# Attention to experts: the order of the bias fold and the table, and who writes the padding rows

**Profile.** The page is one execution under the profiler, slowest core; times in us unless marked ns, Lnnn a source line. Parts: engine busy times, 40 slices in busy tenths (PEclk is TensorE's granted clock), DMA queues, the critical chain, the costliest instruction groups (busy, mean ns, idle before and its releaser), DMA issues. The chain is left out here.

```text
span 2639.6 us, 62820 instructions
## 1 busy us (share of the span) xinstructions
PE 2090.8 (79%) x17788; PEld 1338.7 (51%) x17788; DVE 1752.2 (66%) x5211; ACT 1459.1 (55%) x3386; POOL 1088.8 (41%) x1245
## 2 busy tenths in 40 slices
PE   2799999898999965999818998888888898269940
PEld 1355545554555535999704554544444554157730
DVE  3677777777777733555448878787877875335558
ACT  0366666665666641777503565655655556246644
POOL 1112434433444355777622123333333332456665
PEclk9899999999999975999958999999999999579975
DMA  6233223332223231222333433443333420323345
GB/s 151 58 97 81 71 71 94 88 99 72 71 83 90 53 97 43 69 68 69 72 96 92 105 91 94 108 110 96 87 91 102 113 78 23 107 74 88 87 131 174
DMA packets 212522, 233.89 MB, mean 89 GB/s; under 512 B 30572, under 2 KB 191916, under 8 KB 204012
## 3 DMA queue, kind: packets, MB, share of 16 engines
q1 hardware_dynamic: 192236, 193.55, 28.2%
q0 software_dynamic: 17792, 36.76, 4.4%
q10 hardware_dynamic: 2240, 0.44, 0.1%
HBM read 127.98 MB, written 103.72 MB: 88 GB/s over the span
## 5 line engine op out<-in xcount | busy, mean ns | idle before, releaser
L493 DVE TENSOR_REDUCE neg_max<-m_ps 128x1 f32<-128x384 f32 (+3 forms) x1408 | 861.5, 638 | 334.3 <-PE m_ps L218 321.4
L377 ACT ACTIVATE probs<-s_ps 128x1024 f32<-128x1024 f32 (+3 forms) x1024 | 693.3, 702 | 434.9 <-PE s_ps L180 426.8
L218 PE MATMUL m_ps<-k_stack,q_stack 128*128 128x128 bf16 (+3 forms) x2048 | 514.2, 306 | 0.0
L180 PE MATMUL s_ps<-q_stack,k_stack 128*128 128x512 bf16 (+3 forms) x2048 | 505.7, 302 | 0.0
L213 PE MATMUL m_ps<-causal_sb,ident_sb 128*128 128x128 bf16 (+2 forms) x1408 | 353.2, 251 | 165.8 <-DVE neg_max L493 104.6
L178 PE MATMUL s_ps<-ident_sb,causal_sb 128*128 128x128 bf16 x2048 | 410.4, 221 | 30.1 <-ACT probs L377 19.5
L196 PE MATMUL o_ps<-probs,v_aug 128*32 128x512 f32 (+3 forms) x4096 | 383.2, 446 | 0.5 <-issue 0.4
L1456 POOL DMA_INDIRECT token_out<-x_out,x_ids x278 | 298.4, 1074 | 154.7 <-issue 88.4
L1196 POOL DMA_INDIRECT sorted_in<-route_rows,route_row x256 | 255.9, 1000 | 195.5 <-DVE route_row L1041 112.6
L1390 ACT ACTIVATE x_hidden<-s_ps,x_tile 128x128 f32<-128x128 f32 x828 | 242.8, 366 | 123.8 <-PE s_ps L1357 85.9
L213 PEld LDWEIGHTS m_ps<-causal_sb,ident_sb 128*128 128x128 bf16 x1408 | 137.8, 98 | 313.9 <-DVE neg_max L493 239.4
(11 more groups left out here) (212 smaller groups left out, 2857.8 us busy)
## 6 DMA issues: line engine op xcount, KB each, us to landing
q_stack<-stack_dram SPq DMA_DIRECT2D x64, 512.0 KB
k_stack<-stack_dram SPq DMA_DIRECT2D x64, 512.0 KB
stack_dram<-part SPq DMA_DIRECT2D x64, 384.0 KB
x_rows<-sorted_in SPq DMA_DIRECT2D x278, 65.0 KB
stack_dram<-part SPq DMA_DIRECT2D x64, 256.0 KB
stack_dram<-part SPq DMA_DIRECT2D x64, 128.0 KB
route_shared<-token_out SPq DMA_DIRECT2D x16, 512.0 KB, 4.3
last_got_sb<-token_out SPq DMA_DIRECT2D x16, 512.0 KB, 4.1
```

Source lines behind the costliest of these rows:

```text
L180: last = mm(bank[:, 0:T - kt * P], A.k_stack[:, cur, half, pair, kt * P:(kt + 1) * P], A.q_stack[:, cur, pair, kt * P:T], start=False, sto ...
L218: last = mm(bank[:, h - h0, :], A.q_stack[:, nxt, pair, qt * P:(qt + 1) * P], A.k_stack[:, nxt, half, pair, 0:keys], start=False, stop=(h ...
L377: do(A.probs[:, g % 4, :, 0:T - kt * P], W.s_ps[:, 2 * (g % 2):2 * (g % 2) + 2, 0:T - kt * P], ACT.Exp, scale=SCALE).then_inc(A.probs_read ...
L493: v.tensor_reduce(A.neg_max[:, ph, qt, h0:h0 + heads], W.m_ps[:, g % 2, 0:heads * (qt + 1) * P].rearrange("p (h k) -> p h k", h=heads), AX ...
```

**Starting point.**

| | before |
|---|---|
| median of 3 runs | 2639.1 us (2636.69 to 2645.12) |
| the profiled execution | 2641.44 us, span 2639.6 us |
| busy: TensorE, VectorE, ScalarE, GpSimd | 79%, 66%, 55%, 41% |
| layer 0: the table's products on TensorE, first start to last end | 1022.38 to 1025.39 us |
| layer 0: batch 15's row addresses cast, its counts added | 1009.75, 1010.05 us |
| layer 1: batch 15's counts added | 2295.64 us |
| layer 0: granted TensorE clock 985 to 1041 us, 1041 to 1060 us | 0.50, 0.85 |
| layer 1: granted TensorE clock 2272 to 2331 us, 2331 to 2350 us | 0.50, 0.76 |

**Reference program.**

```python
x = x + ln(attention0(ln(x)))          # latent keys and values, biases
x = x + ln(ffn0(ln(x)))                # mix, layer norm with gain g2 and shift be2, top 2 of 8 experts
x = x + ln(attention1(ln(x)))          # ALiBi
x = x + ln(ffn1(ln(x)))                # top 2 of 14 experts

# the experts of one layer, for token rows `flat` and the router's two choices
h = act(einsum('td,edf->tef', flat, w1) + b1)     # silu in layer 0, gelu in layer 1
y = einsum('tef,efd->ted', h, w2) + b2
out = sum over the two chosen experts of weight * y
```

**Patch.** The writing of padding rows in SBUF moves into the pass n = 17 on GpSimd, ahead of that pass's other work. Their way to DRAM is no longer an indirect scatter by GpSimd: SyncE takes the even experts and ScalarE the odd ones, each reading the first row's address from `pad_row` into a register and sending a plain DMA of 128 rows. On TensorE the fold of the expert biases comes after the table's products.

```diff
@@ attention_gpsimd
         for slot in range(SLOTS):
+            if slot == 0 and isinstance(n, int) and n == B + 1:
+                table_gpsimd(pool, nc, A, R, W)
             if slot == 0 and has(n + 2):
@@ table_gpsimd
     nc.gpsimd.tensor_scalar(W.pads[:, 0:R.n, C:C + 1], W.numbers[:, 0:R.n].unsqueeze(2), 2.0 * P, W.token_first[:, 1:2],
                             ALU.mult, ALU.add).then_inc(W.pads_set, 1)
-    pool.wait_ge(W.pads_set, 2 * R.layer + 2)
-    pool.wait_ge(R.pad_ready, R.layer + 1)
-    for e in range(R.n):
-        pool.indirect_dma_start(W.sorted_in, bass.IndirectOffsetOnAxis(ap=R.pad_row[:, e:e + 1], axis=0),
-                                W.pads[:, e, :], None).then_inc(R.padded, 16)
+
+
+def table_pads(eng, nc, R, W, parity):
+
+    eng.wait_ge(W.pads_set, 2 * R.layer + 2)
+    eng.wait_ge(R.pad_ready, R.layer + 1)
+    for e in range(parity, R.n, 2):
+        row = eng.value_load(R.pad_row[0:1, e:e + 1], min_val=0, max_val=e * REGION + B * T)
+        eng.sem_inc(W.passed, 1)
+        eng.dma_start(W.sorted_in[bass.ds(row, P), :], W.pads[:, e, :]).then_inc(R.padded, 16)
@@ SyncE
                 attention_sync(sp, nc, A, W, R[layer], R[0], X[layer])
+                table_pads(sp, nc, R[layer], W, 0)
                 table_wait(sp, R[layer], True)
@@ TensorE
                 attention_tensor(pe, nc, A, W, R[layer])
+                table_tensor(pe, nc, R[layer], W)
                 if layer == 0:
                     fold_experts_tensor(pe, nc, R[0], X[0], W)
-                table_tensor(pe, nc, R[layer], W)
                 table_wait(pe, R[layer])
@@ ScalarE
                 attention_scalar(act, nc, A, W, R[layer])
+                table_pads(act, nc, R[layer], W, 1)
                 table_wait(act, R[layer])
@@ GpSimd
                 attention_gpsimd(pool, nc, A, W, R[layer], R[0])
-                table_gpsimd(pool, nc, A, R[layer], W)
                 table_wait(pool, R[layer])
```

**Outcome.** The kernel now needs 1.0% less time.

| | before | after |
|---|---|---|
| median | 2640.33 us (2636.69 to 2645.12, 4 runs) | 2615.19 us (2610.88 to 2617.9, 4 runs) |
| ratio, 95% interval | | 0.9895, 0.9881 to 0.9909 |
| profiled execution, span | 2641.44 us, 2639.6 us | 2616.3 us, 2614.5 us |
| busy: TensorE, VectorE, ScalarE, GpSimd | 79%, 66%, 55%, 41% | 80%, 67%, 56%, 41% |
| GpSimd busy | 1088.8 us in 1245 instructions | 1066.3 us in 1223 |

The change makes the kernel 25 us faster by the medians, 28 us by the ratio (its interval is 24 to 31 us of 2640). The 22 indirect scatters of padding rows are gone from GpSimd, and its busy time fell by 22.5 us.

The account below looks back on a forecast made before the run. In the passages from attention to experts, row loads wait on latencies, not throughput: for the table, row scatters and padding rows. Gains of 18 us (layer 1) and 8 us (layer 0) make 26 us: 2613 us, range 2605 to 2624.

Parts of the forecast that it names:

- 18 us in layer 1: Layer 1's passage: net gain, 20 us from earlier row loads against about 2.1 us for the early memset with its tail.
- 8 us in layer 0: Layer 0's passage: net gain; the eight pad scatters vanish, but the fold becomes the last wait.
- GpSimd's single file of scatters: Layer 1: after the last row scatter, memset of 1.63 us and 14 scatters of some 1.26 us precede the row load.
- seven writes per engine at 1.1 us each in layer 1: SyncE and ScalarE send seven plain writes each from about 2297 us, out by 2306 and landed by 2308.
- the landing of the last row scatter in layer 1: Last row scatter decides the layer 1 loads: lands 2.3 to 2.6 us after its issue, near 2308.6 us.
- the forecast 20 us: Layer 1: how much earlier the wait before the row loads ends, before the early memset's cost is taken off.
- The price of the early memset: Memset ahead of a GpSimd step for the last two batches' routing: about 2.1 us in layer 1, 1.5 in layer 0.
- The fold as the new last wait in layer 0: Layer 0: fold runs 1014.8 to 1028.6 us behind the table; first expert product at about 1033.7 instead of 1041.65.
- What follows the passages: Work after both passages stays the same and the clock rises as before, so both gains, 26 us, reach the end.

**Why the prediction was right, and one term of it too large.**

The forecast was 2613 us, 26 us less, as the sum of 18 us in layer 1 and 8 us in layer 0. Measured were 2615.19 us, 25.1 us less by the medians. The passages from attention to experts, read from the last row scatter of batch 13 to the first expert product, became 15.9 us shorter in layer 1 and 8.4 in layer 0, 24.3 together. The main cause is that GpSimd no longer sends the padding rows: with its scatters put back alone, 19.3 of the 25.1 us were lost again.

- **What bounds the passage.** The forecast held that the experts' row loads wait for GpSimd's single file of scatters and not for throughput. That is shown: with the scatters of padding rows put back on GpSimd and all else left as changed, the kernel took 2634.51 us against 2615.19. In layer 1 the 14 scatters stood 1.26 us apart, from 2306.73 to 2323.14 us, and the first row load left 21.1 us after the last row scatter instead of 5.4.
- **Why the plain writes hold up little.** The forecast had seven writes per engine at 1.1 us each in layer 1, sent by about the time of the last row scatter. They took 6.9 and 7.6 us to send, and the last went out at 2301.5 us, the last row scatter at 2301.76. This needs rows that are set early and two senders. With the rows set in SBUF only after attention, the load came 13.6 us after the last row scatter instead of 5.4; with SyncE as the only sender, 10.2 us.
- **The step that was mis-sized: the landing of the last row scatter in layer 1.** It was taken as 2.3 to 2.6 us, the value from the kernel before, where nothing else was written at that time. Beside the plain writes it took 4.6 us (the slowest of its neighbours 5.6), and the load left 5.4 us after the scatter, not about 3.4. The plain writes were slowed as well, and the last of them landed only 0.2 us before the scatter. With no plain writes beside them the row scatters landed in 2.3 to 2.4 us. That took 2 of the forecast 20 us. The size is not fixed: with the fold ahead of the table again, layer 1's code being the same, the load left 4.0 us after the scatter. The time went into the packets: those of the last scatter ended 2.7 us after its start instead of 0.6, while the 16 DMA engines were at least 70% busy from 2300 to 2302.8 us; from the last packet to the landing it was 1.9 us instead of 1.7. The Trainium skill, page "DMA: Bandwidth & Descriptors", section "Latency and other measured facts", puts the fixed cost of a DMA at about 2 us and makes the access to HBM, 0.2 us on average and 2 us at high load, the main part of it. The trace agrees with some 2 us behind the last packet, but the growth of 2.3 us lay nearly all ahead of it.
- **The price of the early memset** was forecast as 2.1 us in layer 1 and 1.5 in layer 0, because it stands in front of a GpSimd step on the routing path. The interval between the last row scatters of batches 13 and 15 grew by 2.2 and 1.3 us, and where the rows are set after attention, in the changed kernel as in the kernel before with only its fold moved, it is 33.3 and 35.7 us, as before the change (33.2 and 35.8).
- **The fold as the new last wait in layer 0.** Forecast was a first expert product at 1033.7 us, set against 1041.65 before, which is the start of its weight load (the product itself started at 1041.85); it came at 1032.30, released by VectorE's copies behind the fold, while the row load had left at 1023.03. Of the 1.4 us that it came earlier than forecast, 1.2 are an earlier arrival at the passage. The fold's new place is worth little: put ahead of the table again in the changed kernel it lengthened layer 0's passage by 2.0 us and left the time at 2613.23 us, and moved alone in the kernel before it gave 2639.15 us, ratio 0.9999.
- **What follows the passages.** The forecast took it to be unchanged, with the clock rising as before. That is not what the traces show, though the parts nearly cancel. Of the 25.1 us between the two profiled spans the passages are 24.3 and an earlier arrival at layer 0's passage 1.2. From layer 0's first product to layer 1's passage the changed kernel took 1234.0 us instead of 1230.2; in the profiles of all eight kernels this stretch lies between 1227.9 and 1234.1 us and does not follow what was changed. From layer 1's first product to the end it took 304.1 us instead of 307.6, and this repeats. Layer 1's experts' loop, from its first product to the last scatter of its output, took 212.2 to 213.3 us in the four kernels in which GpSimd alone or SyncE alone sends the padding rows, and 209.4 to 210.3 in the four in which SyncE and ScalarE share them. The clock can be a part of it: between 5 and 10 us after that product the granted clock was 1.00 (2315.4 to 2320.4 us) and 0.67 before (2337 to 2342 us), and 1.3 of the loop's 3.6 us are there by its 21st tile. It is not all, as with SyncE as the only sender the clock was 0.90 in those five us and the loop took 212.3 us, and with the rows set after attention 0.59 and 210.3 us. The cause stays open. Some luck is in it, then, that the measured 25.1 us came so near the forecast 26: the passages fell short by 1.7 us, and the rest of the kernel gave 0.8.

**What to carry to other kernels.**

When a stage starts behind a queue of many small DMAs, look at who issues them before looking at bytes: 14 scatters of 65 KB in single file were 17.7 us of issue on GpSimd, while each took the DMA engines some 0.3 us. A scatter whose rows are contiguous behind a counted offset needs no scatter, only one address in a register, and two idle engines can send such writes beside GpSimd's. Then ask what becomes last: here it was a fold of 13.8 us in one layer, and in the other the landing of scatters and writes that slowed each other.

**What the runs showed of the hardware.**

First, writes beside each other slow each other's landing more than their bytes suggest. In the changed kernel, 2300 to 2308 us, the DMA engines' busy tenths and GB/s in slices of 0.2 us:

```profile
DMA  9797989898999965943210000000000000000000
GB/s 185 117 154 83 239 146 172 128 128 89 159 133 143 159 65 107 205 89 76 26 23 0 0 0 0 0 0 0 0 0 0 0 0 0 0 0 0 0 0 0
```

Some 145 GB/s until 2302.8 us, yet the engines are 70% busy or more in every slice. The last packet ends at 2304.4 us and the last landing is at 2306.3. Before, in the same window, the scatters are short bursts with gaps, and a slice of 333 GB/s is as busy as one of 159 above:

```profile
DMA  0081000044000009000008000005300000900000
GB/s 0 0 291 42 0 0 0 0 166 167 0 0 0 0 0 333 0 0 0 0 0 312 21 0 0 0 0 208 125 0 0 0 0 21 312 0 0 0 0 0
```

With the rows set after attention the plain writes go out after the row scatters (first slices) and have the engines to themselves: some 120 GB/s keep these only 40 to 50% busy (2290 to 2312 us, slices of 0.55 us):

```profile
DMA  2003030300000443444444444440000313132313
GB/s 106 15 0 121 0 121 0 121 0 0 0 0 0 115 127 115 127 118 124 120 122 121 120 122 120 122 119 2 0 0 0 76 45 73 48 63 58 100 36 85
```

Why packets take longer beside each other no run here shows.

Second, a GpSimd instruction and a VectorE instruction on SBUF can hold each other up. With the padding rows set where GpSimd is idle, VectorE's four normalisations of 1.11 us took 2.19 beside a memset of 1.60 us: the first of them, issued 0.07 us after the memset, ended 0.1 us after it. And before, the pad scatter that ran beside VectorE's 2.36 us multiplication of `w1` (from 1027.22 us) took 2.62 us instead of 0.96:

```profile
1026.52 0.95 POOL L1548 DMA_INDIRECT sorted_in<-probs,route_pad_row  x1 [0.30 <-issue]
1027.78 2.62 POOL L1548 DMA_INDIRECT sorted_in<-probs,route_pad_row  x1 [0.30 <-issue]
```

The Trainium skill, page "SBUF — State Buffer", section "Who interferes with whom", has VectorE and GpSimd share one pair of ports: when VectorE runs in a mode that uses both its ports, as a `tensor_scalar` can, whoever issues first holds the pair for the whole instruction, and the other waits. The trace agrees in both places: the memset came first and was not slowed, and the scatter, which came second, ended 0.8 us after the multiplication.
